# A fused RNN, LSTM, mixture-of-experts and adapter kernel: order of the opening loads, x tiles turned in halves, and where the shared expert's weights are split

### What is the reference?

```python
# x: (16, 256, 256) = batch, time, feature; cond: (16, 256)
x = x + rnn(x, h0=cond)          # h = tanh(h @ Wh + x_t @ Wx + b), 256 steps
x = x + lstm(x, h0=c0=cond)      # gates i, f, o (sigmoid), g (tanh), 256 steps, on the sum above
x = x + moe(x, cond)             # 2 of 4 experts (by batch) + a shared expert, 256 -> 1024 -> 256, tanh gelu
x = x + adapter(x, cond)         # c = layernorm(cond) * gamma + beta; h = gelu(c @ W1 + bias1);
                                 # w = h @ W2 + bias2 gives low-rank parts of two 256x256 products per batch
```

### What was edited?

In the opening, ScalarE's queue issues the load of `AW1` ahead of the three small tables instead of behind them, and SyncE waits for those four loads before it issues the two LSTM weight loads and the eight x loads. The gate bias comes in four transfers instead of eight. The small tables go out behind the first load of the shared expert's weights instead of ahead of it. Of the x tiles that are turned beside the eight leading RNN steps, the first two are turned in two halves, beginning one step earlier; from tile 8 on some are turned and copied out at other steps. In the LSTM's first block the shared weights' high parts start one step later, and the first piece of each step is made between the gates' tangents and the cell's, not behind the step. ScalarE's high part of x waits for one engine's copies instead of both. In later blocks the fill tables move one or two half tiles to the last step, and one expert window moves from step 12 to 13.

```diff
@@ SyncE
+                sp.wait_ge(s["ld_first"], 16 * N_FIRST)
                 for w, name in enumerate(("L1_cond_Wx", "L1_cond_Wh")):
                     sp.dma_start(stage[w]..., wide(a[name])).then_inc(s[f"ld_stage{w}"], 16)
...
-                for i, tile in [*enumerate(IG_TILES), *enumerate(O_TILES, NIG), *enumerate(F_TILES, NIG + 2 * C)]:
-                    sp.dma_start(gate_bias[:, i:i + 1], a["L1_cond_b"][tile * P:(tile + 1) * P].rearrange("(p o) -> p o", o=1)
+                for i, tile in ((0, IG_TILES[0]), (C, IG_TILES[C]), (NIG, O_TILES[0]), (NIG + 2 * C, F_TILES[0])):
+                    sp.dma_start(gate_bias[:, i:i + C],
+                                 a["L1_cond_b"][tile * P:(tile + C) * P].rearrange("(m p) -> p m", p=P)
                                  ).then_inc(s["ld_gate_bias"], 16)
-                small_tables(sp)
                 sp.wait_ge(s["v_wlo"], N_RNN + N_LSTM // 2)
                 sp.dma_start(stage[0]..., wide(a["L2_cond_sw1"])).then_inc(s["ld_stage0"], 16)
+                small_tables(sp)
@@ GpSimd
-            pool.wait_ge(s["ld_gate_bias"], 16 * 8)
+            pool.wait_ge(s["ld_gate_bias"], 16 * 4)
@@ ScalarE
                 load_first(act, (1,))
+                act.dma_start(AW1[:, :, :], a["L3_cond_W1"].rearrange("(c p) n -> p c n", p=P)
+                              ).then_inc(s["ld_first"], 16)
                 for dst, src in ((gamma...), (beta...),
-                                 (bias1[:, :], cols("L3_cond_bias1", C)),
-                                 (AW1[:, :, :], a["L3_cond_W1"].rearrange("(c p) n -> p c n", p=P))):
+                                 (bias1[:, :], cols("L3_cond_bias1", C))):
@@ def x_hi(blk, c)
-                act.wait_ge(s["a_x"], 4 if blk < NB // 2 else 8)
-                act.wait_ge(s["v_x"], 4 if blk < NB // 2 else 8)
+                act.wait_ge(s["v_x" if c else "a_x"], 4 if blk < NB // 2 else 8)
@@ ScalarE, def block_steps
                 for u in range(U):
                     lstm_gates(it, u)
...
+                    for i in SHARED_PIECES[u][:1] if first else ():
+                        shared_weight_hi(i)
...
                     lstm_cell(it, u)
...
-                    for i in SHARED_PIECES[u] if first else ():
-                        ...
-                        weight_hi(shared_piece(i))
+                    for i in SHARED_PIECES[u][1:] if first else ():
+                        shared_weight_hi(i)
@@ TensorE, def transpose_x(k, parts=range(4))
-                for j in range(4):
+                for j in parts:
                     last = nc.tensor.transpose(...)
-                last.then_inc(s["pe_x"], 1)
+                if parts[-1] == 3:
+                    last.then_inc(s["pe_x"], 1)
@@ tables
-HALVES = [0, 3, 2, 1, 3, 2, 2, 2, 1, 4, 2, 1, 3, 2, 2, 2]
-HALVES_LOW = [0, 3, 2, 1, 3, 2, 2, 2, 1, 4, 3, 1, 2, 2, 2, 2]
+HALVES = [0, 3, 2, 1, 3, 2, 2, 2, 1, 3, 2, 1, 3, 2, 2, 3]
+HALVES_LOW = [0, 3, 2, 1, 3, 2, 2, 2, 1, 4, 2, 1, 2, 2, 2, 3]
-X_TURN_FIRST = [(), (), (), (0,), (1,), (), (2,), (3,)]
-X_TURN = [(), (4,), (5,), (6,), (7,), (), (), (8,), (9,), (10,), (11,), (12,), (13,), (14,), (15,), ()]
-X_OUT = [(2, 3), (), (4,), (5,), (6,), (7,), (), ()] + [(k,) for k in range(8, 16)]
+X_TURN_FIRST = [(), (), ((0, (0, 1)),), ((0, (2, 3)),), ((1, (0, 1)),), ((1, (2, 3)),), ((2, range(4)),),
+                ((3, range(4)),)]
+X_TURN = [(), (4,), (5,), (6,), (7,), (), (8,), (9,), (10,), (11,), (12,), (13,), (), (14,), (15,), ()]
+X_OUT = [(2, 3), (), (4,), (5,), (6,), (7,), (), (8,), (9,), (10,), (11,), (12,), (13,), (), (14,), (15,)]
-EXPERT, EXPERT_LOW = (1, 9, 12, 15), (1, 9, 12, 14, 15)
+EXPERT, EXPERT_LOW = (1, 9, 13, 15), (1, 9, 12, 13, 15)
-SHARED_PIECES = [(), (), (), (0,), (1,), (2, 3), (4,), (5,), (6,), (7,), (8, 9), (10,), (11, 12), (13,), (14,), (15,)]
+SHARED_PIECES = [(), (), (), (), (0,), (1,), (2,), (3,), (4,), (5,), (6,), (7, 8), (9,), (10, 11), (12, 13), (14, 15)]
```

More of the change, by code:

```diff
@@ L698, in _, with shared_weight_hi @@
                     x_out(0)
+            def shared_weight_hi(i):
+                if i % N_MATRIX == 0:
+                    act.wait_ge(s[f"ld_stage{i // N_MATRIX}"], 32)
+                if i == 0:
+                    act.wait_ge(s["v_const"], 6)
+                weight_hi(shared_piece(i))
             def block_steps(it, first, last, matrix=False):
@@ L1321, in _, with transpose_x @@
             last.then_inc(s["pe_cond"], 1)
-            def transpose_x(k):
+            def transpose_x(k, parts=range(4)):
                 half, i = divmod(k, 8)
@@ L1562, in _ @@
                 rnn_step(n)
-                for k in X_TURN_FIRST[n]:
-                    transpose_x(k)
+                for k, parts in X_TURN_FIRST[n]:
+                    transpose_x(k, parts)
                 if n == LAG - 3:
```

### What does the profiler show before the change?

One profiled execution on the slowest core, in us unless ns is written; L12 is line 12 of the kernel. 1 busy time (PEld: TensorE's weight loads), 2 busy tenths in 40 slices (PEclk: granted clock), 3 DMA queues, 4 the chain that ended last, 5 costly groups with the idle time before them and its releaser, 6 DMA issues. The chain is left out here.

```text
span 1096.8 us, 56320 instructions
## 1 busy us (share of the span) xinstructions
PE 1064.4 (97%) x22306; PEld 969.6 (88%) x22306; DVE 828.4 (76%) x3573; ACT 646.4 (59%) x2500; POOL 292.1 (27%) x862
## 2 busy tenths in 40 slices
PE   5889999999999999999999998999999999999998
PEld 4889999999999999999999996788888888888887
DVE  6677878878878878887887886876666666676797
ACT  5567777777767777776777765333333333343476
POOL 3323333333333333333333330560000000000041
PEclk9879999999999999999999998999999999999999
DMA  8401211211220200000000011100000000000022
GB/s 271 110 16 54 66 46 35 67 50 34 62 64 21 62 28 14 14 23 19 14 14 4 4 32 13 17 4 2 2 2 2 1 2 2 1 4 2 4 92 82
DMA packets 55194, 37.28 MB, mean 34 GB/s; under 512 B 25576, under 2 KB 53786, under 8 KB 54940
## 3 DMA queue, kind: packets, MB, share of 16 engines
q1 hardware_dynamic: 54196, 33.26, 10.7%
q10 hardware_dynamic: 744, 0.43, 0.2%
HBM read 28.68 MB, written 4.98 MB: 31 GB/s over the span
## 5 line engine op out<-in xcount | busy, mean ns | idle before, releaser
L670 ACT ACTIVATE gel<-bank,seq 128x256 f32<-128x256 f32 x256 | 121.2, 473 | 215.2 <-PE bank L1312 212.4
L1310 PE MATMUL bank<-XHL,WE 128*128 128x256 f16 x768 | 210.0, 273 | 3.1 <-DVE XHL L899 1.4
L1310 PE MATMUL bank<-GH,WE 128*128 128x256 f16 x768 | 209.3, 273 | 2.4 <-DVE GH L926 2.0
L1312 PE MATMUL bank<-XHL,WE 128*128 128x256 f16 x768 | 210.1, 274 | 0.0
L1311 PE MATMUL bank<-XHL,WE 128*128 128x256 f16 x768 | 210.0, 273 | 0.0
L1312 PE MATMUL bank<-GH,WE 128*128 128x256 f16 x768 | 209.5, 273 | 0.0
L1311 PE MATMUL bank<-GH,WE 128*128 128x256 f16 x768 | 209.4, 273 | 0.0
L464 POOL TENSOR_TENSOR RH<-rf,RH 128x32 f16<-128x32 f32 x256 | 71.3, 278 | 410.3 <-ACT RH L608 410.3
L1310 PE MATMUL bank<-seq 128*128 128x64 f16 (+2 forms) x1216 | 153.3, 202 | 2.6 <-DVE oz L959 2.6
L933 DVE CAST GH<-gel 128x256 f16<-128x256 f32 x256 | 78.1, 305 | 102.0 <-ACT gel L670 101.2
L1311 PE MATMUL bank<-seq 128*128 128x64 f16 (+2 forms) x1216 | 153.6, 202 | 0.0
(11 more groups left out here) (221 smaller groups left out, 3364.7 us busy)
## 6 DMA issues: line engine op xcount, KB each, us to landing
stage<-in_L_cond_ew SPq DMA_DIRECT2D x64, 128.0 KB, 2.3
stage<-in_L_cond_W SPq DMA_DIRECT2D x32, 256.0 KB, 3.7
WE<-in_x SPq DMA_DIRECT2D x8, 512.0 KB, 9.6
out<-WE SPq DMA_DIRECT2D x16, 256.0 KB, 2.1
stage<-in_L_cond_sw SPq DMA_DIRECT2D x2, 1024.0 KB, 7.4
scratch<-rows SPq DMA_DIRECT2D x96, 8.0 KB, 1.9
stage<-in_L_cond_Wx SPq DMA_DIRECT2D x1, 1024.0 KB, 7.7
stage<-in_L_cond_Wh SPq DMA_DIRECT2D x1, 1024.0 KB, 9.8
```

The costliest lines, as they stand in the source:

```text
L670: nc.scalar.activation(gel[:, m % 2, :], banks[m % len(banks)][:, 0:256], ACT.Gelu_apprx_tanh, scale=scale, bias=bias).then_inc(s["a_g"], 1)
L1310: MM(out_, w(HI), x(HI), start=start, stop=False, skip_group_check=True)
L1312: return MM(out_, w(HI), x(LO), start=False, stop=stop, skip_group_check=True)
```

### How fast was the old version?

| | |
|---|---|
| time, median of 3 runs | 1096.61 us (1096.29 to 1098.14) |
| the profiled execution's own time | 1098.6 us |
| its span in the profile | 1096.8 us |
| TensorE matmuls (PE) busy | 1064.4 us, 97% |
| TensorE weight loads (PEld) busy | 969.6 us, 88% |
| VectorE (DVE) busy | 828.4 us, 76% |
| ScalarE (ACT) busy | 646.4 us, 59% |
| GpSimd (POOL) busy | 292.1 us, 27% |
| mean granted TensorE clock | 0.986 of full speed |

### What did the forecast say?

It took the opening and first block as bound by latency, the later blocks by PE. Its terms, -3 + 1 - 0.3 - 2.3 - 0.5 = -5.1 us, gave 1091.5 us, range 1086 to 1097.

### Faster or slower?

The edit hardly moved the run time (-0.44%).

| | before | after |
|---|---|---|
| time, median of 7 runs each, same chip | 1097.20 us (1096.29 to 1098.38) | 1092.31 us (1090.37 to 1095.63) |
| ratio, 95% interval | | 0.9956 (0.9941 to 0.9971) |
| the profiled execution's own time, and its span | 1098.6, 1096.8 us | 1092.31, 1090.5 us |
| mean granted clock in it | 0.986 | 0.991 |

A forecast was written before the change was run, and what follows sets the result against it.

The forecast's parts named there:

- The opening's term: Opening: conditioning weight lands 3 us earlier, 1 us taken back for the first x tile, 0.3 us gained by turning in halves.
- 3 us earlier: Opening: the conditioning weight, issued about 1.4 us earlier without 2 MB of LSTM weights beside it, lands as DVE becomes ready.
- The 2 us that the forecast gave to the load order: Opening: 3 us gained from the earlier conditioning weight, with 1 us taken back for the later first x tile.
- the 0.3 us for turning in halves: Opening: turning in halves spreads the 1.09 us of a tile over gaps, gaining 0.3 us.
- The counterweight that the forecast named: Opening: LSTM weights and x issued some 3.5 us later, so the first x tile may land late; 1 us taken back.
- held as a risk only: Opening: gate bias holds GpSimd up before the ninth RNN step, part of the slower case's 6 us against 3 gained.
- The first block's term: First block: the 1.73 us shared weights wait and most of the 1.14 us wait for DVE's x copy go, 2.3 us.
- The clock: First block: with fewer stalls the granted clock, 0.50 in 46 to 50 us, falls later or for less long, 0.5 us.
- Worth nothing within 1 us: Later blocks: moved half tiles leave the number of matmuls alone, so no effect within 1 us either way.
- The strong way to the other side: Opening, first block: delayed x stalls PE, gate bias holds GpSimd, low clock lasts longer; 1099.5 us, chance of slower 0.10.

### Why was the prediction right in its total and wrong in its parts?

**The main cause of the measured gain is what the change does for the LSTM's first block, not the new order of the opening loads.** The time fell by 4.9 us where 5.1 were forecast. With the opening's new load order undone and all else kept, the kernel still took 0.9964 of before (3.9 us less); with that load order alone it took 1.0000. The two halves of the rest were each measured alone: the shared expert's first weights loaded ahead of the small tables, 0.9978; the new schedule of pieces, tiles and tables without any new load order, 0.9978. Each is about 2.4 us, with intervals from about 0.7 to 4.2 us. That the gain arises in the first block is read from the profiles, by the start of each LSTM step's second tangent: from step 0 to 16 the four kernels with the new schedule took 45.8 us on average and the six with the old one 48.3, and in the fourteen blocks behind it (step 16 to 240) the new schedule cost 0.9.

**The opening's term failed: "3 us earlier", less 1, plus 0.3.** DVE's wait for the conditioning weight did shrink from 3.03 to 0.40 us, and the first LSTM step came 2.71 us earlier (28.4 us on average in four kernels with the new order, 30.7 in six without). But three pairs of kernels with and without the new load order (alone: 1.0000 against 1; beside the earlier load of the shared weights: 0.9983 against 0.9978; in the full change: 0.9956 against 0.9964) differ by 0.1 us on average, with an uncertainty of about 1.4 us (the intervals' half widths in quadrature, over three). The 2 us that the forecast gave to the load order are not in the time; the 0.3 us for turning in halves were not measured alone. In the traces, steps 0 to 4 of the first block take 12.2 to 14.6 us with the new order and 11.1 us in four of the six without it (12.1 and 12.6 us in the others, one of them with a pause of PE of 2.32 us that the profile leaves unexplained), so that step 4 starts only 0.7 us earlier on average. Held-back loads pushed back all that SyncE issues after them. That lengthened GpSimd's wait for the gate bias from 0.25 to 3.61 us and, where the shared weights were still last in line, ScalarE's wait for them from 1.73 to 3.10 us.

**The counterweight that the forecast named was another one.** It took 1 us back for the first x tile. In the kernel after, TensorE's weight load for the first half tile waited 0.20 us for x, and nothing later did (0.64 us, once, in the kernel with the early gate bias). The gate bias, held as a risk only, did come late and left PE idle for 1.10 us, but issuing its load 5.9 us earlier removed the wait and showed no gain (0.9962, against 0.9956). Where in steps 0 to 4 the opening's gain went differs by kernel. In the kernel after and in the one with the early gate bias, a granted clock of 0.50 lasted 6.8 us there, against 3.4 us in the kernel with the old opening order. In the two kernels with the new load order and the old schedule it lasted 3.5 us, no longer than in most kernels with the old order; there PE waited 1.48 and 1.55 us for GpSimd, which had itself waited 4.66 and 4.22 us for the gate bias. Why the low stretch is longer in some was not tested.

**The first block's term was right in kind, and its size came out too small.** Both waits that the forecast priced at 2.3 us are gone (1.73 us for the shared weights, 1.14 us for DVE's copy of x). Everything but the opening's load order measured 3.9 us (interval 1.4 to 6.4), where the forecast had 2.8 with the clock, so the shortfall is not clear of the noise. What the forecast did not name is a chain between two in-order engines. ScalarE made each weight piece's high part at the end of a step; DVE stood waiting for it (4.9 us from 40 to 78 us) with `oz`, the sum for the next step's output gate, behind it in its queue, and ScalarE then waited 6.9 us for that. In the kernel after the two are 0.2 and 2.3 us. The Trainium skill, "DVE: scalar operands, raw-bit mode, write accounting and state across instructions", section 5, calls the DVE's queue "one in-order queue"; the trace agrees: at 40.92 us the low part starts after a wait of 1.30 us, and `oz` starts behind it, at 41.47.

How much of the block's gain is this chain is open. Steps 4 to 16 took 32.56 us against 37.48 before, but the clock lost in them, (1 - granted clock) x length, differed as much: 3.9 us against 12.0. The kernel with the new schedule and the early gate bias lost 8.5 us there and took 35.40 us; three kernels with the old schedule lost 8.6 to 9.0 us and took 35.7 to 36.1. So at a like clock the new schedule is only 0.3 to 0.7 us shorter in these single profiles, and most of the 4.9 us between the two profiles goes with the clock. In the same way the place of the pieces alone cut the two waits to 1.3 and 2.4 us and steps 4 to 16 to 33.40 us in its profile, yet its time was 0.9997 of before.

**The clock was named with the right sign and put too low.** The forecast gave it 0.5 us. The lost clock of the whole span, (1 - mean granted clock) x span, averaged over all timed executions, fell from 11.8 to 9.4 us; at the 0.65 us of time per us that go together over 76 executions of the kernel before, that is 1.6 us of the 4.9. This is association, not a tested cause. A direct test failed to separate clock and stalls: nine matmuls put into PE's idle microsecond at 41 us only moved the fall of the clock by a microsecond, and the time stayed (0.9996). The Trainium skill, "TensorE: Matmul & The Clock Gate", section Terms, puts the penalty at about the throttled time times (1 - K/N), the share of pulses held back; that would be 1.0 us per us of the lost clock as defined here, and the executions show 0.65.

**"Worth nothing within 1 us" held for the moved half tiles, as far as profiles show; they were not timed alone.** In blocks 1 to 8 step 10 became 0.33 us shorter and step 15 0.33 us longer. In blocks 9 to 14 step 10 gained only 0.09 to 0.16 us for the same 0.33, and step 9 another 0.20 in four of the six. From step 16 to 240, kernels with the new tables took on average 560.4 us (4 profiles) and those with the old ones 559.5 (6 profiles): a cost of 0.9 us. The strong way to the other side, 1099.5 us, did not happen: even with the opening's order alone, where GpSimd waited 4.66 us for the gate bias and ScalarE 3.10 us for the shared weights, the time was that of before, not above it.

So that the sum met the measured 4.9 us so closely was luck: by the medians the forecast had about 2 us too much for the opening and about as much too little for the first block and its clock, and the two errors cancelled.

### What carries over to other kernels?

When two in-order engines share a job (high part on one, low part on the other), look at what stands behind the waiting half in its queue: put the first half where its engine waits anyway, early enough that the second never does. A transfer that is held back holds back everything its queue issues later; list those followers and their first users before counting the gain. In a stage that is bound by latency, read each profile as one draw: in three kernels whose code is the same up to there, the first LSTM step's second tangent started between 29.6 and 32.1 us, and the lost clock of one kernel had a standard deviation of 2.4 us, as much as any one term here. So parts need their own timed runs, and two profiles are compared together with the clock lost in the stretch compared.

### What did the runs show of the hardware?

- The granted clock fell to 0.50, the lower of its two levels, with PE only partly idle ahead of it (busy 0.54 and 0.37 us in the two microseconds around the start of the fall, in the kernel with the early gate bias). It also held through longer idling: in the run with only the opening's load order PE was busy 0.15, 0.00 and 0.08 in 41 to 44 us, and the clock was granted in full until 44 us. The same idling went both ways: in the kernel before and in the one with the old opening order PE was busy 0.54 us of 33 to 34 us and else at least 0.93 of each microsecond from 29 to 41; the clock stayed full until 42.6 us in the first and fell at 35.4 us, for 3.4 us, in the second.
- A DMA of two gate bias columns, 1 KB, element by element, held SyncE's queue for 1.2 to 1.4 us each in the kernel after, against 0.39 and 0.47 us for an LSTM weight load of 1 MB. The four took 5.36 us, and GpSimd could start on them only at 29.91 us. The x loads of 512 KB right before them took as long, 1.38 us each (eight in 11.06 us), so that the small elements are the reason is not shown. The Trainium skill, "DMA: Bandwidth & Descriptors", Rules for kernel authors, says of a non-contiguous last dimension: "Lowers to one descriptor per element"; the trace agrees in kind: 1052 packets under 512 bytes in 20 to 28 us, where the four loads write 1024 elements, against 80 in 12 to 20 us.
- Without 2 MB of LSTM weights beside them, and with the weight issued first, the conditioning weight and its three small tables let DVE start at 8.19 us where it had started at 10.85 (8.27 to 8.90 us in the three other kernels with the new order). In the five other kernels with the old order it started between 10.26 and 12.16 us.
